# Putting an attention mask into two PSUM banks one by one instead of together

## What was changed

The mask of a full tile was put into both banks by four matmuls in the order A, B, A, B, after both banks had been waited for. Now the two matmuls of bank A come first, then bank A's scores and a row-max slot, then the wait for bank B, the two mask matmuls of bank B, and its scores. The number of matmuls and what each computes stay.

```diff
-            def mask_units(tau, bank_a, bank_b):
+            def mask_unit(tau, bank, crossed):
+
                 t = tau % KT
                 w = width(t)
                 if w < P:
-                    for bank in (bank_a, bank_b):
-                        nc.tensor.matmul(scores[bank][0:w, :], ident_bf[0:w, 0:w],
-                                         mbiasT[0:w, par, t:t + 1, :].broadcast_to([w, 2, S]), start=True, stop=True)
+                    nc.tensor.matmul(scores[bank][0:w, :], ident_bf[0:w, 0:w],
+                                     mbiasT[0:w, par, t:t + 1, :].broadcast_to([w, 2, S]), start=True, stop=True)
                     return
                 for at in (0, 64):
-                    rows, across = slice(at, at + 64), slice(64 - at, 128 - at)
-                    nc.tensor.matmul(scores[bank_a][rows, :], ident_bf[rows, rows],
-                                     mbiasT[rows, par, t:t + 1, :].broadcast_to([64, 2, S]), start=True, stop=True)
-                    nc.tensor.matmul(scores[bank_b][across, :], ident_bf[rows, rows],
-                                     mbiasX[rows, par, t:t + 1, :].broadcast_to([64, 2, S]), start=True, stop=True)
+                    rows = slice(at, at + 64)
+                    to, bias = (slice(64 - at, 128 - at), mbiasX) if crossed else (rows, mbiasT)
+                    nc.tensor.matmul(scores[bank][to, :], ident_bf[rows, rows],
+                                     bias[rows, par, t:t + 1, :].broadcast_to([64, 2, S]), start=True, stop=True)
...
-                        bank_b = slot()
-                        mask_units(tau, bank_a, bank_b)
+                        mask_unit(tau, bank_a, False)
                     score_unit(2 * tau, bank_a)
                 if mx_on and 2 * tau in slots:
                     rowmax_slot(2 * tau)
                 if exp:
-                    if first:
-                        bank_b = slot()
+                    bank_b = slot()
+                    if not first:
+                        mask_unit(tau, bank_b, True)
                     score_unit(2 * tau + 1, bank_b)
```

## The program it belongs to

```python
def _L1_xattn_ref(value, key, query, mask, Wq, Wk, Wv, Wo, bo):   # 16 batches, 16 heads of 8
    q = (query @ Wq.T).reshape(n, q_len, HEADS, D_K)              # q_len 256
    k = (key @ Wk.T).reshape(n, key.shape[1], HEADS, D_K)         # 1601 keys
    v = (value @ Wv.T).reshape(n, value.shape[1], HEADS, D_K)
    scores = jnp.einsum('nqhd,nkhd->nhqk', q, k)
    scores = jnp.where(mask == 0, jnp.float32(NEG_INF), scores)
    attn = jax.nn.softmax(scores / jnp.sqrt(jnp.float32(D_K)), axis=-1)
    out = jnp.einsum('nhql,nlhd->nqhd', attn, v).reshape(n, q_len, D_MODEL)
    return out @ Wo.T + bo
```

## Where the time went without the edit

| what | value |
|---|---|
| time, median of 3 runs | 3516.01 us (3514.46 to 3527.02) |
| profiled execution, own time | 3522.85 us |
| its span | 3521.1 us |
| TensorE busy, matmuls | 3158.3 us (90%) |
| VectorE busy | 2319.8 us (66%) |
| ScalarE busy | 2246.6 us (64%) |
| mask matmuls on bank A, line 353 | 1536 x 397 ns, 314.5 us busy |
| mask matmuls on bank B, line 355 | 1536 x 402 ns, 314.5 us busy |

### One profiled run, no edit

One profiled execution on the slowest core, in us unless ns is written; L12 is line 12 of the kernel. 1 busy time (PEld: TensorE's weight loads), 2 busy tenths in 40 slices (PEclk: granted clock), 3 DMA queues, 4 the chain that ended last, 5 costly groups with the idle time before them and its releaser, 6 DMA issues. The chain is left out here.

```text
span 3521.1 us, 81516 instructions
## 1 busy us (share of the span) xinstructions
PE 3158.3 (90%) x31648; PEld 1354.1 (38%) x31648; DVE 2319.8 (66%) x4267; ACT 2246.6 (64%) x4420; POOL 754.9 (21%) x675
## 2 busy tenths in 40 slices
PE   0799999999999978299999999999999999869999
PEld 0243333433343325123333333333333333325665
DVE  1888888888888927276666666666666566325555
ACT  0288888888888877126666766666666666742222
POOL 3232222222232012332222222221222211000000
PEclk8699999999999989669999999999999999989999
DMA  4434433443344100443444333333444332010000
GB/s 102 78 68 99 86 68 73 95 92 77 68 84 95 28 8 1 99 83 74 90 90 90 73 83 79 59 76 82 90 90 90 71 79 38 11 37 7 6 6 7
DMA packets 90088, 231.45 MB, mean 66 GB/s; under 512 B 16169, under 2 KB 50393, under 8 KB 83578
## 3 DMA queue, kind: packets, MB, share of 16 engines
q1 hardware_dynamic: 86650, 213.86, 30.6%
q10 hardware_dynamic: 3072, 12.59, 1.5%
HBM read 158.56 MB, written 54.92 MB: 61 GB/s over the span
## 5 line engine op out<-in xcount | busy, mean ns | idle before, releaser
L545 ACT ACTIVATE probs<-a_scores 128x512 f32<-128x512 f32 (+1 forms) x3328 | 1789.4, 598 | 454.3 <-PE a_scores L364 430.6
L652 DVE CUSTOM_DVE_ANT_1 a_masked<-a_rowmax,a_mbias 128x802 bf16<-128x802 f32 x1024 | 980.6, 991 | 587.3 <-PE a_rowmax L400 581.0
L646 DVE TENSOR_REDUCE a_mx<-a_rowmax 128x2 f32<-128x802 f32 x1024 | 971.4, 990 | 203.7 <-PE a_rowmax L400 190.9
L376 PE MATMUL a_pv<-probs,vx 128*9 128x256 f32 (+1 forms) x13344 | 1038.5, 383 | 4.3 <-issue 3.9
L400 PE MATMUL a_rowmax<-kx,qx 49*128 49x401 bf16 x4096 | 897.8, 346 | 116.0 <-PEq L387 75.1
L364 PE MATMUL a_scores<-qx,kx 52*128 52x256 bf16 (+1 forms) x6656 | 948.6, 274 | 13.0 <-issue 4.7
L364 PEld LDWEIGHTS a_scores<-qx,kx 52*128 52x128 bf16 (+1 forms) x6656 | 354.8, 96 | 591.3 <-ACT probs L545 286.8
L400 PEld LDWEIGHTS a_rowmax<-kx,qx 49*128 49x128 bf16 x4096 | 290.4, 95 | 237.2 <-DVE a_mx L646 98.6
L353 PE MATMUL a_scores<-a_mbiasT,ident_bf 64*64 64x512 bf16 x1536 | 314.5, 397 | 73.4 <-ACT probs L545 70.8
L376 PEld LDWEIGHTS a_pv<-probs,vx 128*9 128x9 f32 (+1 forms) x13344 | 198.3, 88 | 389.1 <-issue 269.5
L683 POOL CAST a_nparts<-a_nm 128x16 bf16<-128x16 f32 x64 | 12.7, 198 | 1515.1 <-POOLq L694 990.3
(11 more groups left out here) (139 smaller groups left out, 2271.0 us busy)
## 6 DMA issues: line engine op xcount, KB each, us to landing
key_parts<-a_kparts SPq DMA_DIRECT2D x64, 600.4 KB, 9.7
kx<-key_parts SPq DMA_DIRECT2D x128, 300.2 KB
a_ctxT<-in_ctxT SPq DMA_DIRECT2D x32, 800.5 KB, 4.4
kx<-key_parts SPq DMA_DIRECT2D x128, 200.1 KB
a_mask_in<-in_mask SPq DMA_DIRECT2D x16, 1601.0 KB, 17.8
kx<-key_parts SPq DMA_DIRECT2D x128, 100.1 KB
qx<-query_parts SPq DMA_DIRECT2D x128, 96.0 KB
a_mbiasX<-a_mbiasT ACTq DMA_DIRECT2D x32, 384.0 KB, 5.1
```

Source lines behind the costliest of these rows:

```text
L376: mm = nc.tensor.matmul(pv[at:at + DH + 1, 0:S], vx[0:w, of, t, 2 * (2 * g + pp) + j, :], probs[0:w, (2 * tau + j) % NPB, pp * S:(pp + 1) ...
L545: nc.scalar.activation(probs[0:w, u % NPB, :], scores[bank][0:w, :], ACT.Exp, scale=SCALE)\
L646: nc.vector.tensor_reduce(mx[:, qt, :, p, quarter], src, AX.X, ALU.max)\
L652: nc.vector.tensor_tensor_reduce(masked[:, k % 2], src, over, 1.0, LOWEST, ALU.add, ALU.max, mx[:, qt, j, p, half:half + 1]).then_inc(rm_f ...
```

## Expected

The prediction took mostly TensorE to bound layer 1's full key tiles: 338 us added by second mask phases and parted scores, less at most 68.2 us of waits, is +270 us, so 3780 us, range 3640 to 3880 us.

## On the chip

Slower: a run takes 8.8% more time than it did.

The changed kernel takes 3825.72 us (median; 3823.67 to 3828.07) against 3516.63 us before: 1.0877 times as long, 95% interval 1.0859 to 1.0894, or 309 us more. The profiled execution has a span of 3826.2 us, 305.1 us more than before. The layer 1 loop, from its first mask load to the first mask load of its last key tile in the trace, grew from 1563.1 to 1864.9 us, that is by 301.8 us: nearly all of the change is there.

A forecast was written before the change was run, and what follows sets the result against it.

The forecast's parts named there:

- What bounds the kernel: TensorE, in layer 1: Layer 1's 768 full key tiles: mostly TensorE bounds them, at 1.56 us for a tile with two row-max pairs.
- this wait would not be won back: Layer 1: the 343.1 us ScalarE waits for scores are not gained, since the exponentials follow TensorE's pace.
- A second mask phase of up to 0.34 us in each full tile: Layer 1's 768 full tiles: two mask quarters last about as long as four, adding up to 0.34 us each.
- 0.10 us a tile for parting the scores: Full tiles of layer 1: bank B's mask between both banks' scores reduces their overlap, estimated at 0.10 us a tile.
- At most 68.2 us of waits removed: Layer 1, ahead of bank A's scores: the wait for bank B goes, at most TensorE's 68.2 us of idle time.
- The sum: Layer 1: 768 x 0.44 = 338 us added, at most 68.2 us of waits removed, together +270 us.
- The strongest way to the other side: Layer 1: earlier bank A scores, second mask hidden behind idle array rows, 68.2 us waits gone: about 3450 us; faster 0.07.

## Looking back

### Why the prediction was right in the outcome, and which sizes were off

The prediction was 3780 us, with a range of 3640 to 3880; the measured time is 3825.72 us.

**Main cause.** The mask of a full key tile is made by four 64x64 matmuls, one on each quarter of TensorE's array. Side by side they took 0.34 us a tile, for both banks. The changed kernel issues two of them, then bank A's scores, then the other two. Each pair leaves half of the array empty and takes 0.33 us, and the second pair parts the two banks' scores, which had been running at the same time on the two halves of the array's rows. With bank B's mask left out of the changed kernel, and its scores right behind bank A's again, it took 3385.77 us instead of 3825.72.

**What bounds the kernel: TensorE, in layer 1.** Right. TensorE's busy time rose by 400 us and ScalarE's wait for scores in layer 1 from 343.1 to 438.5 us, the wait for the first scores left out. The prediction's point that this wait would not be won back held: exponentials follow TensorE.

**A second mask phase of up to 0.34 us in each full tile.** Right: 0.33 us, and 251 us more in the masks over the layer (306.5 to 557.8). The experiments split it. When both pairs stayed together ahead of the scores but used the same two quarters, so that they could not overlap, the mask took 0.55 us and the kernel 3658.91 us: 0.21 us a tile is the streaming of a second half-empty pair. The other 0.12 us of the pair's 0.33 came where it stood alone between matmuls of another tile shape: there its weights were not loaded while the scores streamed (the weight loads pause for 0.21 to 0.33 us before them), and with both pairs together the second pair's loads began 0.03 us after the first pair's. The Trainium skill, TensorEngine Tiling (Array Packing), section Key Properties, says that changing the tiling mode, not just the tile, drains TensorE. By that rule 64x64 masks between 64x128 scores drain it on each side, and the traces agree: 0.33 us for the pair alone, 0.21 to 0.22 us more when the second follows the first. No run changed the tile shape alone, so that the shape is the reason is argued and not shown.

**0.10 us a tile for parting the scores.** This is the step that was mis-sized. The prediction put it between nothing and a further pair. Medians of the traces: in tiles without row-max the scores took 0.33 us together and 0.32 + 0.32 apart (0.31 more); in tiles with two row-max pairs 0.67 together and 0.45 + 0.45 apart (0.23 more); with one pair in a full tile, 0.67 against 0.45 + 0.32 (0.10 more). Over the layer the stretches grew by 165.7 us, or 0.20 us for each of 832 tiles, where 77 us were expected. By the medians it is 181 us, as the stretches of before held 15 us more of waits and half clock. The 0.40 us of the four score matmuls in one row was the hint: they ran in pairs, and two alone also take a stretch of 0.32 us.

**At most 68.2 us of waits removed.** Also mis-sized, the other way: the stretches that hold TensorE's waits for ScalarE shrank by 115 us (62.8 + 52.5). The 68.2 us were the idle time between drawn matmuls ahead of the masks of full tiles alone. The narrow tiles' masks had another 16.3 us in the trace of before, which the prediction left out. And a bar is drawn beyond the point where the next stretch can begin: values drawn from 2106.41 for 0.62 us, to 2107.03, had the next mask's load at 2106.95 already, 0.08 us sooner. A wait first hides below that tail; for the 269 waits of both kinds (207 and 62) this would be some 22 us, an estimate from that one overlap. Together that is 106 of the 115 us; the rest was not traced to its rows. Stretches compared from load to load show a wait whole: in tiles without row-max and with the next mask right behind, that of the values took 0.81 us before and 0.55 after. In the changed kernel without bank B's mask the later wait gave the same 115.8 us. In the changed kernel itself most of it would have gone anyway: with the wait put back ahead of bank A's mask a batch took 119.5 instead of 117.5 us at full clock, some 31 us in 16 batches. A likely reason, which no run tests, is that bank A's exponential there starts well ahead of the tile's end, as bank B's mask is still to come.

**The sum.** Expected 338 - 68 = +270 us; found 251 + 166 - 115 = +302 us in layer 1, 309 us in the measured time. Work was under-sized by some 79 us and the waits given back by 47, and the two errors cancelled in part: that the total came within 46 us is partly luck. The waits that went are 28% of the work that came (115 of 417 us).

**The strongest way to the other side,** the second mask hidden behind idle rows of the array at about 3450 us, did not come: bank B's mask pair took its 0.33 us as a stretch of its own, after bank A's scores and their row-max, in tiles of every kind. That the waits can go is real: with bank B's mask left out the kernel took 3385.77 us, and 115.8 us of waits had gone.

### What to carry to other kernels

Matmuls that fill different parts of the array are worth nothing one by one: moving some of them past matmuls of another tile shape cost a whole phase of its own here, and again what it parted. Before a wait is moved, take the time from the first load of a stretch to the first load of the next, tile by tile and over all kinds of tiles, and compare it with its shortest cases; the busy time of a line hides overlaps, and the idle time between drawn bars hides a part of the waits. A later wait for the second of two buffers can be worth much (116 us with the work in between left out), if it comes without splitting the work that used to overlap. It also covers a late release: when ScalarE was held up by a slow issue, TensorE stood idle for 0.69 us with the later wait and for 1.74 to 1.82 us with both waits first.

### What was not expected of the hardware

The changed kernel with the wait for bank B put back ahead of bank A's mask (4020.02 us) lost TensorE's full clock (2.4 GHz) four times in layer 1, for 75 to 79 us each, at 1.2 GHz, in two profiled executions on two chips and at the same places. In the 400 us window that ends 200 us before the first fall TensorE was busy for 395.12 us at a granted clock of 1.00. The changed kernel, which is busier still (400.00 of 400 us in that window), kept 1.00 there and after it. The two differ only in where one wait stands.

All eight falls came in the same way. ScalarE's sequencer took 1.91 to 1.99 us to issue a copy of the mask, which it issues in 0.61 or 0.62 us in other batches of that kernel; its next exponential was late; TensorE, waiting for the bank, stood idle for 1.74 to 1.82 us; and from where it resumed the clock was at half, although TensorE was then busy for 78.47 of 78.50 us. Idle time alone does not decide it. In the unchanged kernel TensorE was idle in layer 1 for 2.28 us once and for 3.44 us once, with 3.4 and 10.2 us of half clock beside them; and with the four mask matmuls together but issued bank by bank it was idle for 1.79 us twice, with 3.4 us of half clock after one and none after the other. Why the issue is slow in those four batches, and why the half clock lasts for 75 to 79 us there, was not tested and stays open.
